# The rows of tiles 1 to 3 are normed in a turned layout from a host-turned copy of x

## What was changed

For tiles 1 to 3 the transposes, the normed rows in f16 and the copies out of `pT` are gone. The host hands over a second copy of x, `xt`, with the features ahead of the rows. The statistics are taken as before from the rows, in steps 5, 7, ..., 19. In step 21 SyncE stores the 1,024 means and the 1,024 scales to DRAM (4 bytes an element), waits for both, and loads each back to all 128 partitions (`row_bc`, 512 KB each). In steps 26, 28, ..., 40 VectorE subtracts the means from one block of `xt` and multiplies by the scales, straight into `xnt`. `xt` comes in two buffers; the load of the next block but one is issued when a block is done. `x_sums` is done once, for all rows, in step 42, the two `xb` in steps 44 and 45, and `keep_xb` in steps 46 and 47. Tile 0 stays as it was.

```diff
+    xt_d = din("xt", [2, DM, SEQ])
...
+    stat_d = dtmp("stat", [NT, 2, T], F32)
...
+    row_bc = [place(f"rowb{i}", T, F32, slot_at(10, 4 * KB * i)) for i in range(2)]
+    xtk = [place(f"xtk{i}", T, F32, slot_at(10, 8 * KB + 4 * KB * i)) for i in range(2)]
...
+    def stat_at(t, k):
+        return (k - 5) // 2 if t < NT - 1 and 5 <= k < 5 + 2 * NB and k % 2 else None
+    def feat_at(t, k):
+        return (k - 26) // 2 if t < NT - 1 and 26 <= k < 42 and k % 2 == 0 else None
...
+        def xt_load(t, k):
+            r0 = (t % 2) * T
+            e.dma_start(xtk[k % 2][:], xt_d[t // 2, k * 128:(k + 1) * 128, r0:r0 + T]).then_inc(xt_in[k % 2], 16)
+        def norm_tick(t, k):
+            if t == NT - 1:
+                return
+            if k == 0:
+                e.wait_ge(mm_p, n_p(group(t, 1, 15), "P3"))
+                xt_load(t + 1, 0)
+                xt_load(t + 1, 1)
+            c = stat_at(t, k)
+            if c is not None and c + 4 < NB:
+                e.wait_ge(v_norm, n_norm(t + 1, c, 3))
+                x_load(t + 1, c + 4)
+            if k == 21:
+                cc = (t + 1) * NB
+                e.wait_ge(g_norm, n_rstd(t + 1, NB - 1))
+                means = mv[:, 2 * cc:2 * cc + 16].rearrange("p (c s) -> p c s", s=2)[:, :, 0]
+                for i, src in enumerate((means, rstd[:, cc:cc + NB])):
+                    e.dma_start(stat_d[t + 1, i].rearrange("(c p) -> p c", p=128), src,
+                                allow_slow_non_contiguous=True).then_inc(row_st, 16)
+                e.wait_ge(row_st, 32 * (t + 1))
+                for i in range(2):
+                    src = stat_d[t + 1, i]
+                    e.dma_start(row_bc[i][:], bass.AP(src.tensor, src.offset, [[0, 128], [1, T]])).then_inc(row_in, 16)
+            n = feat_at(t, k - 1)
+            if n is not None and n + 2 < 8:
+                e.wait_ge(v_norm, n_feat(t + 1, n, 2))
+                xt_load(t + 1, n + 2)
...
         def last_layer(t):
             G = group(t, 1, 15)
...
             e.dma_start(w3t[:], rowcast(rows_d[3])).then_inc(w3s_in, 16)
             for n, name in enumerate(W3_PROD):
                 for k in range(8 * n, 8 * n + 8):
-                    part = norm_part(t, k)
-                    if part is not None and part[1] == 1 and part[0] + 4 < NB:
-                        e.wait_ge(v_norm, n_norm(t + 1, part[0], 4))
-                        x_load(t + 1, part[0] + 4)
+                    norm_tick(t, k)
...
         def xb(t, f):
-            e.wait_ge(*turned_by(t, 4 * f + 3))
+            if t == 0:
+                e.wait_ge(*turned_by(4 * f + 3))
+            else:
+                e.wait_ge(v_norm, n_feat(t, 7, 2))
...
-            part = norm_part(t, k)
-            if part is not None and part[1] == 2:
-                transposes(t + 1, part[0])
-            if xb_after(t, k - 1) is not None:
-                xb(t + 1, xb_after(t, k - 1))
+            if t < NT - 1 and k in (44, 45):
+                xb(t + 1, k - 44)
...
-        def normed(t, c):
-            cc = t * NB + c
-            e.wait_ge(g_norm, n_rstd(t, c))
-            if c >= 2:
-                e.wait_ge(mm_t, cc - 1)
-            e.tensor_scalar(xnb[c % 2][:], xbuf(t, c)[:], mv[:, 2 * cc:2 * cc + 1], rstd[:, cc:cc + 1],
-                            op0=OP.subtract, op1=OP.mult).then_inc(v_norm, 1)
-
-        def turned(t, c):
-            e.wait_ge(mm_t, t * NB + c + 1)
+        def turned(c):
+            e.wait_ge(mm_t, c + 1)
             e.tensor_copy(xnt[:].rearrange("p (k n) -> p k n", k=8)[:, :, c * 128:(c + 1) * 128],
-                          turn_bank(t, c)[:].rearrange("p (k n) -> p k n", k=8)).then_inc(v_norm, 1)
-            if t > 0 and c >= 4:
-                x_sums(t, c)
+                          turn_bank(c)[:].rearrange("p (k n) -> p k n", k=8)).then_inc(v_norm, 1)
+        def feat_normed(t, k):
+            if k == 0:
+                e.wait_ge(row_in, 32 * t)
+            e.wait_ge(xt_in[k % 2], 16 * (4 * (t - 1) + k // 2 + 1))
+            e.tensor_tensor(xtk[k % 2][:], xtk[k % 2][:], row_bc[0][:], op=OP.subtract).then_inc(v_norm, 1)
+            e.wait_ge(v_norm, n_feat(t, k, 1))
+            e.tensor_tensor(xnt[:, k * T:(k + 1) * T], xtk[k % 2][:], row_bc[1][:], op=OP.mult).then_inc(v_norm, 1)
...
-        def x_sums(t, c):
+        def x_sums(t):
             xn = xnt[:].rearrange("p (k n) -> p k n", k=8)
-            lo, hi = slice((c - 4) * 128, (c - 3) * 128), slice(c * 128, (c + 1) * 128)
-            X = {a: xsum[a][:].rearrange("p (k n) -> p k n", k=4)[:, :, lo] for a in xsum}
-            e.wait_ge(*turned_by(t, c))
+            lo, hi = slice(0, HALF), slice(HALF, T)
+            X = {a: xsum[a][:].rearrange("p (k n) -> p k n", k=4) for a in xsum}
+            e.wait_ge(v_norm, n_feat(t, 7, 2))
             e.tensor_tensor(X["T3"], xn[:, 4:8, hi], xn[:, 0:4, hi], op=OP.subtract).then_inc(v_xsum, 1)
...
-            part = norm_part(t, k)
-            if part is not None:
-                (stats, normed, turned)[part[1]](t + 1, part[0])
-            if xb_after(t, k - 2) is not None:
-                keep_xb(t + 1, xb_after(t, k - 2))
+            if stat_at(t, k) is not None:
+                stats(t + 1, stat_at(t, k))
+            if feat_at(t, k) is not None:
+                feat_normed(t + 1, feat_at(t, k))
+            if t < NT - 1 and k == 42:
+                x_sums(t + 1)
+            if t < NT - 1 and k in (46, 47):
+                keep_xb(t + 1, k - 46)
...
-                        part = norm_part(t, k)
-                        if part is not None and part[1] == 0:
-                            rstd_of(t + 1, part[0])
+                        if stat_at(t, k) is not None:
+                            rstd_of(t + 1, stat_at(t, k))
...
+    return [dict(common, x=np.ascontiguousarray(x[2 * c:2 * c + 2]),
+                 xt=np.ascontiguousarray(x[2 * c:2 * c + 2].transpose(0, 2, 1))) for c in range(8)]
```

More of the change, by code:

```diff
@@ L173, in _build @@
     gb_in = S("gb_in")
+    row_st, row_in = S("row_st"), S("row_in")
+    xt_in = [S(f"xt_in{i}") for i in range(2)]
     x_in = [S(f"x_in{i}") for i in range(NB)]
@@ L229, in n_w1, with n_xsum @@
         return 4 * p + ("S3", "S2", "S1", "S4").index(name) + 1 if t == 0 else 4 * NG + 2 * p + ("S1", "S4").index(name) + 1
-    def n_xsum(t, c, name):
-        return 8 + 16 * (t - 1) + 4 * (c - 4) + ("T3", "T2", "T1", "T4").index(name) + 1
+    def n_xsum(t, name):
+        return 8 + 4 * (t - 1) + ("T3", "T2", "T1", "T4").index(name) + 1
     def n_xsum0(c, name):
@@ L254, in n_norm, with n_feat, turned_by, turn_bank @@
             return c * 3 + op
-        return 32 + (t - 1) * 43 + c * 5 + op + (2 if c > 4 or (c == 4 and op > 3) else 0)
+        return 32 + (t - 1) * 43 + c * 3 + op
+    def n_feat(t, k, op):
+        return 32 + (t - 1) * 43 + 3 * NB + 2 * k + op
     def n_xb(t, f):
-        return 32 + (t - 1) * 43 + (25 if f == 0 else 43) if t else 31 + f
+        return 32 + (t - 1) * 43 + 42 + f if t else 31 + f
     def n_rstd(t, c):
         return 3 * NB + 2 * ((t - 1) * NB + c + 1) if t else 3 * c + 3
[L263 to L273, removed]
+    def turned_by(c):
+        return (a_tr, c + 1) if c < 3 else (v_norm, 3 * NB + c - 2)
+    def turn_bank(c):
+        return pT0 if c % 2 else pT
     def xb_bank(t, f):
@@ L386, in scan_step @@
         return n if 0 <= n < NSTEP else None
[L388 to L394, removed]
-        part = norm_part(t, k)
-        return part[0] // 4 if part is not None and part[1] == 2 and part[0] % 4 == 3 else None
+    def stat_at(t, k):
+        return (k - 5) // 2 if t < NT - 1 and 5 <= k < 5 + 2 * NB and k % 2 else None
+    def feat_at(t, k):
+        return (k - 26) // 2 if t < NT - 1 and 26 <= k < 42 and k % 2 == 0 else None
     def l1_cell_free(e, t, p, i):
@@ L534, in last_layer_0 @@
                         for k in range(2):
-                            part = norm_part(0, 2 * j + k)
-                            if part is not None and part[1] == 1 and part[0] + 4 < NB:
-                                e.wait_ge(v_norm, n_norm(1, part[0], 4))
-                                x_load(1, part[0] + 4)
+                            norm_tick(0, 2 * j + k)
         def last_layer(t):
@@ L658, in tensor_program, with transposes @@
     def tensor_program(e):
-        def transposes(t, c):
-            cc = t * NB + c
-            e.wait_ge(*normed_by(t, c))
-            if cc == 0:
+        def transposes(c):
+            e.wait_ge(a_nm, c + 1)
+            if c == 0:
                 e.wait_ge(c3, 16)
[L664 to L667, removed]
             elif c > 1:
-                e.wait_ge(*turned_by(0, c - 2))
+                e.wait_ge(*turned_by(c - 2))
             for j in range(8):
-                i = e.transpose(turn_bank(t, c)[:, j * 128:(j + 1) * 128], xnb[c % 2][:, j * 128:(j + 1) * 128], eyeb[:])
```

(48 more changed lines are left out.)

## The program it belongs to

```python
xn = layernorm(x)                                   # no gain, no bias
xB = xn @ B.T
state[t] = tanh(state[t-1] @ A.T + xB[t])           # scan over the sequence
attn = layernorm(state @ C.T + D * xn + xn) * gamma + beta
h = silu((xn @ W1.T) * s1) * ((xn @ W2.T) * s2)     # 1024 -> 4096
h = gelu((h @ H1.T) * s3)                           # 4096 -> 4096
h = gelu((h @ H2.T) * s4)                           # 4096 -> 4096
out = x + attn + (h @ W3.T) * s5                    # 4096 -> 1024
```

## The kernel as it stood

| | |
|---|---|
| median of the timed runs | 4435.26 us |
| profiled execution, its own time | 4439.14 us |
| its span, slowest core (core 2) | 4437.4 us |
| spans of the eight cores | 4415.6 to 4437.4 us |
| TensorE (PE) busy | 4352.7 us, 98% |
| VectorE (DVE) busy | 2330.1 us, 53% |
| ScalarE (ACT), GpSimd (POOL) busy | 864.1 us, 551.6 us |
| chain that ended last | PE 91%, DMA 5%, DVE 2%, issue 1% |
| HBM read, written | 597.88 MB, 146.80 MB |
| load of 512 KB of `w3b`, issue to landing | 4.8 us (median) |

### Profiler output for the unedited kernel

The page is one execution under the profiler, slowest core; times in us unless marked ns, Lnnn a source line. Parts: engine busy times, 40 slices in busy tenths (PEclk is TensorE's granted clock), DMA queues, the critical chain, the costliest instruction groups (busy, mean ns, idle before and its releaser), DMA issues.

```text
span 4437.4 us, 59631 instructions; the slowest of 8 cores (4415.6 to 4437.4 us)
## 1 busy us (share of the span) xinstructions
PE 4352.7 (98%) x20228; PEld 1990.3 (45%) x20416; DVE 2330.1 (53%) x3216; ACT 864.1 (19%) x1375; POOL 551.6 (12%) x614
## 2 busy tenths in 40 slices
PE   7899998999999999999999999999999999999999
PEld 3344443444444444444444444444444444444444
DVE  8964345533586444653477433465357733355443
ACT  3322211110132221111123222111102322111110
POOL 3420102210131000110033100010013300001001
PEclk9999999999999999999999999999999999999999
DMA  8799899987544442432564222333265422243325
GB/s 171 179 194 185 180 187 206 212 180 213 195 155 140 162 142 87 148 119 81 177 206 155 98 91 81 117 128 113 82 208 189 156 78 93 79 131 124 105 85 190
DMA packets 184982, 645.77 MB, mean 146 GB/s; under 512 B 20976, under 2 KB 21104, under 8 KB 184432
## 3 DMA queue, kind: packets, MB, share of 16 engines
q1 hardware_dynamic: 157392, 547.49, 36.2%
q0 software_dynamic: 27296, 94.45, 14.9%
HBM read 597.88 MB, written 146.80 MB: 168 GB/s over the span
## 4 chain that ended last, share of the span: by engine, by line
PE 91%; DMA 5%; DVE 2%; issue 1%; POOL 0%; SPq 0%; DVEq 0%; POOLq 0%; ACT 0%; ACTq 0%
PE ps L715 66%; PE ps L802 10%; PE ps L782 7%; PE pS L802 3%; PE ps L750 2%; PE pC L802 2%; DMA wcb<-h2t 2%; DMA h2b<-wcb 1%; PE pS L696 1%; DVE wch L1118 1%; DMA wch<-w12t 1%; DMA w12b<-wch 1%; DMA bbc<-brow 1%; DMA xs<-x 0%; DVE wch L1120 0%
## 5 line engine op out<-in xcount | busy, mean ns | idle before, releaser
L715 PE MATMUL ps<-slh,wch 128*128 128x512 f16 x7152 | 1577.0, 380 | 2.9 <-DVE slh L1073 1.8
L715 PE MATMUL ps<-slb,wcb 128*128 128x512 bf16 x7020 | 1550.1, 380 | 24.4 <-DVE wcb L1314 13.4
L715 PEld LDWEIGHTS ps<-slb,wcb 128*128 128x128 bf16 x7168 | 702.2, 98 | 867.5 <-issue 26.2
L715 PEld LDWEIGHTS ps<-slh,wch 128*128 128x128 f16 x7152 | 703.2, 98 | 821.0 <-issue 9.1
L1354 DVE TENSOR_TENSOR u<-ps,s 128x512 f32<-128x512 f32 x128 | 88.5, 692 | 544.5 <-PE ps L715 544.5
L802 PE MATMUL ps<-xnt,wch 128*128 128x512 f16 x1280 | 310.9, 380 | 2.0 <-ACT s1hi L1425 0.3
L782 PE MATMUL ps<-wcb,slb 128*128 128x512 bf16 x1315 | 292.3, 379 | 1.5
L802 PE MATMUL ps<-xT,wch 128*128 128x512 f16 x1024 | 262.7, 379 | 16.0 <-DVE wch L1120 14.3
L1475 ACT ACTIVATE slb<-u,spks 128x512 bf16<-128x512 f32 x128 | 92.4, 722 | 761.6 <-DVE u L1364 761.5
L1370 DVE TENSOR_TENSOR ps<-ps,s 128x512 f32<-128x512 f32 x128 | 89.4, 698 | 247.8 <-PE ps L715 245.4
L1471 ACT ACTIVATE slb<-ps,spks 128x512 bf16<-128x512 f32 x128 | 87.9, 687 | 648.9 <-PE ps L715 636.3
(11 more groups left out here) (131 smaller groups left out, 3605.0 us busy)
## 6 DMA issues: line engine op xcount, KB each, us to landing
wch<-h1b SPq DMA_DIRECT2D x192, 512.0 KB, 3.4
wcb<-h2b SPq DMA_DIRECT2D x192, 512.0 KB, 3.4
wch<-w12b SPq DMA_DIRECT2D x128, 512.0 KB, 3.5
wcb<-w3b SPq DMA_DIRECT2D x68, 512.0 KB, 4.8
wcb<-h2t POOLq DMA_DIRECT2D x64, 512.0 KB, 11.8
h2b<-wcb SPq DMA_DIRECT2D x64, 512.0 KB, 9.0
wch<-h1t POOLq DMA_DIRECT2D x63, 512.0 KB, 11.8
h1b<-wch SPq DMA_DIRECT2D x63, 512.0 KB, 9.7
```

The source lines that it names most:

```text
L715: i = e.matmul(bank[:], w[:, k * 128:(k + 1) * 128], x[:, k * HALF:(k + 1) * HALF], start=(first and k == 0), stop=(k == NG - 1), skip_gro ...
```

## A guess before measuring

TensorE was taken to bound the last layers of tiles 1 and 2, busy 97.47 of 98 us. From 4435.3 us, less 10.8 for transposes, plus 6 of waiting, came 4430 us, range 4419 to 4456, no change by 2%.

## On the chip

Run time went up by 2.2%.

The changed kernel takes 1.0221 times as long as the kernel before (95% interval 1.0199 to 1.0243). Against 4434 us that is 4532 us, 98 us more: slower beyond doubt, though the interval just leaves open whether by over 2%.

The account below looks back on a forecast made before the run.

Parts of the forecast that it names:

- The gain: Last layers, TensorE's chain: eight groups of eight transposes leave each of three layers, 0.45 us a group, 10.8 us.
- the round trip of the rows: Before the first block: small-element store 6 to 10 us, 512 KB load 4.8 us, against 11 us available; called a draw.
- The sum: Whole kernel: 4435.3 - 10.8 + 6 = 4430 us, with DMA's share up about 0.16 but below full.
- Tile 0's has room: Tile 0's last layer: no evictions in most of its units, so no waiting was charged there.
- 3 us of waiting: Last layers of tiles 1 and 2: late rows cost 3 us of waiting in each.
- VectorE's work: Off the chain: 16 f32 operations a tile, 1.35 us each, 2.7 us a block; VectorE falls some 3 us behind.
- The strongest way to the other side: Stores over 30 us delay SyncE's weight loads; TensorE waits some 30 us in three tiles, 4530 us; slower: chance 0.05.

Follow-up runs that it names:

- two other kernels: Changed kernel with only two blocks of `xt` loaded per tile, 1.016; changed kernel with blocks, x_sums and xb six steps later, 4518.15 and 4530.19 us.

## Afterwards

### Why the prediction was wrong

The prediction was 4430 us, no change, range 4419 to 4456; the kernel takes 4532 us by the ratio (1.0221, interval 1.0199 to 1.0243). The main cause is the round trip of the means and scales through DRAM: the rows reach VectorE some 28 us after the last statistic, and while the stores are under way SyncE issues no weight loads. With the round trip left out and the rows taken from constants at the start of the layer, the ratio was 1.0091, so that 58 of the 98 us are the round trip's. The store is slow because of its 1,024 pieces of 4 bytes: with stores of the same size in runs of 32 bytes (both filled with the scales, in another order) the ratio was 1.0129, so that about 41 us hang on that.

- **The gain.** It said that 24 groups of eight transposes, at 0.45 us each, leave the chain: 10.8 us, 3.6 us in each last layer. They did leave, but no run shows the gain whole. With the round trip and the later loads of `xt` both taken away, tile 2's last layer took 100.6 to 105.9 us on the eight cores, against 103.5 us before, and only two cores (100.6 and 100.7 us) came near the 99.9 us that were to be had. And what was added was ten times as large (98 + 10.8 = 109 us).
- **The step that failed: the round trip of the rows.** It put the store at 6 to 10 us and the two rows at the 4.8 us of an ordinary 512 KB load, called that a draw with the time at hand, and gave it 3 us of waiting in each of two tiles. On core 6 in tile 1 the scales' store took 12.55 us and the two rows 14.38 us, together 28 us with the issues. An ordinary load was the wrong measure for the store, whose time is not that of its 4 KB nor of traffic beside it: during the 12.6 us the DMA share was 0.19 and 7 GB/s were moved. The page "DMA: Bandwidth & Descriptors" of the Trainium skill, section "Specifications", asks for 512 bytes or more in a transfer for line rate and has smaller ones read, modify and write. The runs agree that small pieces are dear, and go further: 4 KB in pieces of 4 bytes landed in about 12.5 us, in pieces of 32 bytes in 2.2 to 2.8 us, both far below that size; that they are read and rewritten, no run here shows. Why the rows took 14.38 us stays open, since behind equally slow stores in two other kernels their median was 6.2 and 6.4 us.
- **A term that was missing: the loads of `xt`.** The sum asked only what VectorE's blocks take and whether DMA is full. `xt` has two buffers, and the next load can leave only when a block is done and SyncE comes to it in its program; it then takes 9.7 us (median, core 6), while two blocks take 5 to 7 us. With rows from constants, two blocks loaded in a tile gave 1.0031 (0.9998 to 1.0063) and all eight 1.0091 (1.0066 to 1.0116): 27 us.
- **"Tile 0's has room"** was wrong by the largest amount: its last layer grew by 37.9 us. The argument was that few evictions stand among its units. But the first two blocks stand in VectorE's program just ahead of the evictions of the second quarter. VectorE waited 31.9 us for the rows there, and TensorE 21.8 us (17.7 and 4.1) for the banks behind it. Another 7.0 us of waiting came from evictions of the first quarter, which stood behind VectorE's wait for the rows of x.
- **"3 us of waiting"** also missed that a wait costs more than itself: in tile 1, 22.3 us of waits came with some 10.7 us more in the matmuls, at a granted clock of 0.90 for the layer against 1.00.
- **VectorE's work** was put at 1.35 us an operation and measured at 1.22 us (median); it was said to leave VectorE 3 us behind. With the round trip and the later loads of `xt` taken away the kernel took 14 us more than before (1.0031, 0.9998 to 1.0063), though the transposes were gone too. So VectorE's work, the four new loads that were left and the later xb together cost at most some 25 us (14 + 10.8), and no run tells them apart.
- **The strongest way to the other side** named 4530 us: stores of over 30 us, and weight loads held by SyncE. The time came out by luck, the mechanism only in part. The store took 12.55 us. The held weight loads were real in tile 1, where TensorE waited 10.8 of its 22.3 us for weights and only 2.3 us once the stores were short; in tile 0 it waited for no weights but 40.0 us for VectorE. Moving all these transfers to ScalarE, so that SyncE held nothing back, did not help (1.0282): the waits for weights were all but gone, and the scales' store, now beside them at a DMA share of 0.97, took 29.75 us.

Left open: the 14 us that remain with both parts taken away. The trace puts most of them into tile 0, where VectorE waited 27.9 us for the rows of x of the next tile, against 6.4 us before, behind 2 MB of new loads, and TensorE 9.8 us for evictions behind that; it was not tried by itself. Nor is it shown how the 58 us of the round trip divide between VectorE's wait and SyncE's. That it is not VectorE's wait for the rows alone, one run shows: with the blocks six steps later that wait fell from 61.2 to 7.0 us, and the kernel still took 4518.15 and 4530.19 us, as waits for `xt` and weights took its place.

### What to carry to other kernels

A way out of TensorE that goes through DRAM and back is a chain of transfers, each after the other; price it as a chain, each link by a transfer of the same kind, and ask which operations of the engines stand behind its end in program order. When an engine's program is full to 98%, a few microseconds of work on it are cheaper than a wait for a round trip that it can't see past. If small values must be sent to DRAM, count the pieces and not only the bytes: the same 4 KB took 12.55 us in 1,024 pieces and 2.77 us in 128. Letting each partition write its values side by side gives fewer pieces, but also another order in DRAM, and whatever reads the rows must match it; no correct kernel of that kind was built here.

### What the runs showed of the hardware

Two stores of 4 KB, 1,024 pieces of 4 bytes each, landed in 11.6 to 14.5 us (core 6 of the changed kernel), though hardly anything ran beside them: in tile 1 the DMA share was 0.19 and 7 GB/s were moved. With another engine's loads beside it (share 0.97, 211 GB/s) one took 29.75 us. In pieces of 32 bytes they landed in 2.2 us (median of six, core 6). The two broadcast rows behind them landed in 11.8 us (median, core 6) in the changed kernel and in 4.8 us behind the stores of 32-byte pieces, but in 6.2 and 6.4 us behind stores of 4-byte pieces in two other kernels, so the pieces alone do not explain the 11.8 us. After a wait of 7.19 us eight matmuls took 3.33 us, and the same group 1.89 us a little later, with the granted clock of the whole layer at 0.90 against 1.00 before.
